# Early-fusion block: reading the embedding's input in its order in SBUF and sorting the columns in ScalarE's copy

## The chip, the cores and the metric

The kernel runs on one NeuronCore of a Trainium2 chip. The metric is the device time of one execution in microseconds; three executions of the kernel before gave 6502.01, 6504.26 and 6509.55 us, so the time before is their median, 6504.26 us.

## The reference

Four batches of an image-like series `x` (4 x 64 channels x 128 time steps x 64 variables) are cut along time into 16 overlapping patches (16 steps long, 8 apart, the end padded with the last step), each patch is Fourier transformed and projected with `W` to 64 features, and 512 text tokens are put behind the 1024 tokens. Two layers follow (relative-position attention, and attention over a product-key memory), both added to the residual. Cut to what matters here:

```python
x_emb = x_emb @ W.T
return x_emb.reshape(B, V * N, -1)          # tokens: variable-major, patch-minor
...
h = _L0_tok_ref(x, L0_tok_W)
h = jnp.concatenate([h, txt], axis=1)       # (4, 1536, 64)
h = h + attention(layernorm(h));  h = h + product_key_attention(layernorm(h))
```

What matters is the order of the tokens: token number = v * 16 + n, with v the variable (64 of them) and n the patch (16 of them).

## The kernel before, in words

The program has two parts. The **opening** makes the tokens, keys and values of all four batches and stores them in DRAM. The **main part** then walks 48 tiles of 128 tokens through both layers; its order is written out by hand (`row`, `pipelined`), every engine walks the same list, and GpSimd gathers table rows for it with indirect DMAs (L508).

The change lies in the opening. The Fourier transform and `W` are folded into one weight `wtok` (two times 64 channels on the 128 partitions, 8 steps, 64 features). A batch of `x` lies in SBUF in `xin[par]` as it lies in DRAM: on each partition 128 time steps by 64 variables, time outermost; partitions 64 to 127 hold the same data 8 steps later. Time is n * 8 + p (patch n, step p within the stride). TensorE makes the embedding with 8 steps p, and for each p two products of 512 columns (L535), summed over p in two PSUM banks; every float32 product stands in the trace as two TensorE instructions, so there are 32 instructions a batch.

Then, one batch after another and mostly one engine after another: ScalarE copies the embedding from PSUM to `embT` (L830); TensorE transposes it into token rows (L541); ScalarE copies these (L834), having put the text tokens beside them (L832), for which it waits for `staged_free`, that is, until GpSimd's four stores of the batch before have landed; VectorE normalizes twice (L991 to L1036); TensorE transposes (L548), ScalarE copies (L837), TensorE makes keys (L553) and values (L557), and then begins the embedding of the next batch, as soon as `x_in[par]` says that its input has landed. SyncE issues the loads of `x` two batches ahead, into two buffers (L411 to L414, behind `tok_made`). GpSimd issues the four stores (L487, L489, L491, L493). The main part begins when the last stores have landed.

Of the kernel before, what the change touches and what calls it, by code (L numbers as in the profile page):

```python
# [12 lines left out]
ACT = mybir.ActivationFunctionType  # L13
AX = mybir.AxisListType

P = 128
B, C, T, V = 4, 64, 128, 64
PATCH, STRIDE = 16, 8
NPATCH = (T + STRIDE - PATCH) // STRIDE + 1
FREQ = PATCH // 2 + 1  # L20
D = 64
# [3 lines left out]
NTOK = V * NPATCH // P  # L25
# [6 lines left out]
BANK = 512  # L32
# [196 lines left out]
def program(nc, a, out):  # L229
# [10 lines left out]
    with ExitStack() as ctx:  # L240
# [7 lines left out]
        ps = ctx.enter_context(nc.psum_tensor("ps", [P, 8 * BANK], F32))  # L248
# [17 lines left out]
        xin = [union[:, i * T * V:(i + 1) * T * V] for i in range(2)]  # L266
# [41 lines left out]
        embT = kT[0:D, 3, 0:NTOK * P]  # L308
# [8 lines left out]
        wtok = pko[:].rearrange("p h d -> p (h d)")[:, 0:PATCH // 2 * D].rearrange("p (a d) -> p a d", d=D)  # L317
# [60 lines left out]
        def stand(eng):  # L378

            eng.sem_inc(passed, 1)  # L380
# [134 lines left out]
        def _(pe):  # L515

            pe.wait_ge(weights_in, 16 * N_LOADS)
            for c in range(C * D // BANK):
                last = pe.matmul(ps[0:PATCH, c * BANK:(c + 1) * BANK], dft[:], w18[:, c * BANK:(c + 1) * BANK],
                                 start=True, stop=True)  # L520
# [3 lines left out]
            with pe.Fori(0, B // 2) as i:  # L524
                for par in range(2):
                    b = i * 2 + par

                    pe.wait_ge(x_in[par], i * 48 + 48)
                    pe.wait_ge(k_kept, b + 1)
                    pe.wait_ge(tok_kept, b + 1)  # L530
                    xv = xin[par].rearrange("k (n p v) -> k p v n", p=STRIDE, v=V)
                    vs = BANK // NPATCH
                    for p in range(STRIDE):
                        for k in range(V // vs):
                            last = pe.matmul(ps[0:D, k * BANK:(k + 1) * BANK], wtok[:, p, :], xv[:, p, k * vs:(k + 1) * vs, :],  # L535
                                             start=(p == 0), stop=(p == STRIDE - 1))
                    last.then_inc(emb_made, 1)
                    pe.wait_ge(emb_kept, b + 1)
                    stand(pe)
                    for k in range(NTOK):  # L540
                        last = pe.transpose(ps[:, k * D:(k + 1) * D], embT[:, k * P:(k + 1) * P], ident[0:D, 0:D])  # L541
                    last.then_inc(tok_made, 1)

                    pe.wait_ge(v_kept, b + 1)
                    pe.wait_ge(ln_made, b + 1)
                    stand(pe)
                    for k in range(NT):
                        last = pe.transpose(ps[0:D, (2 + k // 4) * BANK + (k % 4) * P:(2 + k // 4) * BANK + (k % 4 + 1) * P],  # L548
                                            ln_n[:, k, :], ident[:])
                    last.then_inc(xT_made, 1)  # L550
                    pe.wait_ge(xT_kept, b + 1)
                    for c in range(3):
                        last = pe.matmul(ps[:, (5 + c) * BANK:(6 + c) * BANK], wk2[:], xTs[:, c * BANK:(c + 1) * BANK],  # L553
                                         start=True, stop=True)
                    last.then_inc(k_made, 1)
                    for k in range(NT):
                        last = pe.matmul(ps[:, 2 * BANK + k * D:2 * BANK + (k + 1) * D], xTs[:, k * P:(k + 1) * P], wv[:],  # L557
                                         start=True, stop=True)
                    last.then_inc(v_made, 1)
# [3 lines left out]
            def walk_pe(plan, b, at):  # L563
                def score_bank(use):

                    _, _, last = use
                    if last:
                        pe.wait_ge(freed[last[0]], at(last[0], last[1]))
                    elif plan is not OPENING:
                        pe.wait_ge(freed["act"], at("act", 0))  # L570
                        pe.wait_ge(freed["dve"], at("dve", 0))
                        stand(pe)

                def turned_bank(key):

                    _, bank, last = plan.t[key]
                    if last is not None:
                        pe.wait_ge(turned_kept, at("t", last + 1))
                    elif plan is not OPENING:
                        pe.wait_ge(turned_kept, at("t", 0))  # L580
                    return T_ps[bank]
# [235 lines left out]
        def _(act):  # L817
# [9 lines left out]
            act.activation(wtok_p[:, 2048:4096], ps[0:PATCH, 2048:4096], ACT.Copy).then_inc(wtok_made, 1)  # L827
            with act.Fori(0, B) as b:
                act.wait_ge(emb_made, b + 1)
                act.activation(embT, ps[0:D, 0:NTOK * P], ACT.Copy).then_inc(emb_kept, 1)  # L830
                act.wait_ge(staged_free, b + 1)
                act.activation(h0s[:, NTOK:, :], txts[:, bass.ds(b, 1)].rearrange("p b t d -> p (b t) d"), ACT.Copy)  # L832
                act.wait_ge(tok_made, b + 3)
                act.activation(h0s[:, 0:NTOK, :].rearrange("p t d -> p (t d)"), ps[:, 0:NTOK * D],  # L834
                               ACT.Copy).then_inc(tok_kept, 1)
                act.wait_ge(xT_made, b + 2)
                act.activation(xTs, ps[0:D, 2 * BANK:5 * BANK], ACT.Copy).then_inc(xT_kept, 1)  # L837
                act.wait_ge(k_made, b + 1)
                act.activation(kst, ps[D:P, 5 * BANK:8 * BANK], ACT.Identity,
                               bias=bk2[D:P, 0:1]).then_inc(k_kept, 1)  # L840

            def walk_act(plan, b, at):
# [84 lines left out]
                for step in plan.order:  # L927
# [22 lines left out]
                    elif kind == "sim":  # L950
                        for i, (n, bank, _) in enumerate(plan.s[step]):
                            act.wait_ge(scores_ready, at("s", n + 1))
                            act.activation(sim[:].rearrange("p (q i) k -> p q i k", i=4)[:, :, i, :],
                                           S_ps[:, bank * BANK:bank * BANK + 4 * NKEY].rearrange("p (q k) -> p q k", q=4),
                                           ACT.Copy).then_inc(freed["act"], 1)
                    elif kind == "build":
                        keep_build(*step[1:])
                    elif kind == "apply":
                        keep_applied(*step[1:])
                    elif kind == "soft":  # L960
                        act.wait_ge(exp_asked, b * NT + t + 1)
                        act.activation(fin[:], fin[:], ACT.Exp).then_inc(exp_made, 1)
                    elif kind == "index":
                        keep_index(t)
                    elif kind == "mix":
                        keep_mix(*step[1:])
                    elif kind == "mixT":
                        keep_turned_mix(*step[1:])
                    elif kind == "turnv":
                        keep_values(t)  # L970
                    elif kind == "carry":
                        for p in range(PAIRS):
                            n = GROUP * sum(("mixT", NT, g) in plan.t for g in range(p, GROUPS, PAIRS))
                            act.activation(kT[:, p, 0:P].rearrange("p (q r) -> p q r", q=4)[:, :, 0:n],
                                           kT[:, p, S:S + P].rearrange("p (q r) -> p q r", q=4)[:, :, 0:n], ACT.Copy)
                        act.activation(kT[:, PAIRS:, 0:P], kT[:, PAIRS:, S:S + P], ACT.Copy)
                    elif kind == "wo":
                        copy_bank(step, pko[:].rearrange("p h d -> p (h d)"))
# [384 lines left out]
```

## Time and profile before

| | before |
|---|---|
| median of 3 runs | 6504.26 us (6502.01 to 6509.55) |
| the profiled execution's own time | 6501.67 us |
| its span, first to last instruction | 6499.7 us |
| granted TensorE clock, mean over the span | 0.879 of full speed |
| TensorE matmul, busy | 5079.1 us (78%) |
| TensorE weight load, busy | 3941.8 us (61%) |
| VectorE, busy | 4553.4 us (70%) |
| ScalarE, busy | 2764.9 us (43%) |
| GpSimd, busy | 4413.6 us (68%) |

The busy times overlap, so they don't add up to the span. The profiled execution spends 6501.67 - 6499.7 = 2.0 us outside its span. The granted clock is a share of TensorE's full 2.4 GHz; 0.50 is 1.2 GHz. Matmul instructions are pipelined: the duration of one is longer than the distance from its start to the next one's start (its pitch), and it is the pitch that a row of instructions costs. The starts of the weight loads ("PEld") show the pitch directly.

### The profile page before, as it was taken

Reading aid. Unit: us, or ns where it says so; the run is one execution under the profiler, and the core shown is the slowest. Engines: PE = TensorE matmul, PEld = TensorE weight load, DVE = VectorE, ACT = ScalarE, POOL = GpSimd, SP = SyncE. Lnnn points to the kernel's source line nnn. Section 1 sums busy time; section 2 is a strip of 40 time slices with the busy share of each in tenths; the row PEclk is TensorE's granted clock in tenths of the full one; section 3 lists DMA queues with packets and bytes.
Section 4 is the critical chain, followed back from the end, with each engine's and each line's share of the span. In section 5 each row is a group of like instructions: output and inputs, shape, how many; then the busy total and the mean of one; then the engine's idle time right before and its main releaser. Section 6 shows DMA issues by size and latency. Waiting matters only on the chain.

```text
span 6499.7 us, 150729 instructions
## 1 busy us (share of the span) xinstructions
PE 5079.1 (78%) x47144; PEld 3941.8 (61%) x47144; DVE 4553.4 (70%) x16861; ACT 2764.9 (43%) x8051; POOL 4413.6 (68%) x4629
## 2 busy tenths in 40 slices
PE   4557777888888867788888777788888777778867
PEld 1235666666666656666676566666667666666656
DVE  1357767777776776777777776777777767677752
ACT  0023334444554434444555433444555443444434
POOL 0007777777777677777777677777777677777774
PEclk8768788899998888999999888999999878899978
DMA  5212332332332323233333233332323323323321
GB/s 108 48 27 78 93 95 80 94 95 81 98 95 78 89 81 94 82 92 94 85 94 89 78 94 85 89 93 84 95 80 94 90 80 93 94 80 93 92 78 49
DMA packets 298018, 554.00 MB, mean 85 GB/s; under 512 B 115572, under 2 KB 119668, under 8 KB 296692
## 3 DMA queue, kind: packets, MB, share of 16 engines
q0 software_dynamic: 149024, 308.58, 18.1%
q1 hardware_dynamic: 148214, 235.64, 11.9%
q8 instruction: 414, 6.78, 0.4%
q14 instruction: 366, 3.00, 0.2%
HBM read 535.73 MB, written 8.13 MB: 84 GB/s over the span
## 4 chain that ended last, share of the span: by engine, by line
POOL 44%; PE 22%; issue 18%; DVE 7%; ACT 3%; DVEq 2%; DMA 2%; SPq 0%; POOLq 0%; ACTq 0%
POOL union L508 44%; PE ps L628 4%; PE ps L761 4%; PE ps L656 2%; PE ps L640 2%; PE ps L535 2%; PE ps L746 1%; PE ps L611 1%; PE ps L780 1%; PE ps L624 1%; ACT union L856 1%; DVE rowpart L1094 1%; PE ps L675 1%; ACT union L864 1%; DVEq L1097 1%
## 5 line engine op out<-in xcount | busy, mean ns | idle before, releaser
L508 POOL DMA_INDIRECT union<-in_kv,index x4608 | 4399.9, 955 | 1700.6 <-issue 1629.5
L864 ACT ACTIVATE union<-ps 128x512 f32<-128x512 f32 (+3 forms) x1344 | 676.4, 551 | 1233.8 <-PE ps L640 1229.9
L856 ACT ACTIVATE union<-ps,rowmax 128x512 f32<-128x512 f32 (+3 forms) x1344 | 847.6, 641 | 157.4 <-DVE rowmax L1098 141.3
L1094 DVE TENSOR_REDUCE rowpart<-ps 128x1 f32<-128x512 f32 (+3 forms) x1216 | 728.3, 642 | 211.3 <-PE ps L628 171.5
L640 PEld LDWEIGHTS ps<-ident,union 128*128 128x128 f32 x4800 | 596.7, 148 | 320.0 <-issue 315.9
L761 PE MATMUL ps<-spread,union 128*128 128x128 f32 x6144 | 726.9, 280 | 11.0 <-ACT union L864 6.3
L761 PEld LDWEIGHTS ps<-spread,union 128*128 128x128 f32 x6144 | 714.0, 196 | 16.4 <-issue 12.3
L780 PE MATMUL ps<-union,band 128*32 128x128 f32 x9216 | 377.5, 314 | 421.4 <-DMA union<-in_kv,index 419.9
L640 PE MATMUL ps<-ident,union 128*128 128x128 f32 x4800 | 666.0, 285 | 24.4 <-ACT union L856 13.2
L746 PE MATMUL ps<-union 64*128 64x128 f32 x6144 | 485.3, 300 | 184.6 <-ACT union L864 99.2
L628 PE MATMUL ps<-kT,q2T 128*128 128x512 f32 (+3 forms) x1344 | 617.2, 587 | 2.8 <-ACT union L856 2.8
L656 PE MATMUL ps<-union,v 128*64 128x128 f32 (+1 forms) x9600 | 594.7, 295 | 30.1 <-ACT spread L894 20.2
L611 PE MATMUL ps<-kfeat,union 128*128 128x512 f32 (+3 forms) x1440 | 581.3, 549 | 13.3 <-ACT union L856 13.3
L746 PEld LDWEIGHTS ps<-union 64*128 64x128 f32 x6144 | 418.1, 203 | 263.3 <-issue 263.2
L780 PEld LDWEIGHTS ps<-union,band 128*32 128x32 f32 x9216 | 289.0, 125 | 458.8 <-issue 443.6
L894 ACT ACTIVATE spread<-ps 128x512 f32<-128x512 f32 x768 | 416.9, 594 | 352.6 <-PE ps L746 350.0
L656 PEld LDWEIGHTS ps<-union,v 128*64 128x64 f32 (+1 forms) x9600 | 435.7, 125 | 128.3 <-issue 40.0
L1081 DVE COPY_PREDICATED ps<-upper,ps 128x128 f32<-128x128 int32 x192 | 56.0, 291 | 481.6 <-PE ps L611 481.6
L611 PEld LDWEIGHTS ps<-kfeat,union 128*128 128x128 f32 x1440 | 270.3, 211 | 186.7 <-issue 141.1
L624 PE MATMUL ps<-kT,q2T 128*128 128x128 f32 x768 | 223.1, 379 | 190.0 <-DVE scratch_v L1061 116.6
L1234 DVE TENSOR_REDUCE picked<-scratch_v 128x32 f32<-128x1600 f32 x192 | 349.4, 1820 | 15.3 <-issue 0.4
L1232 DVE TENSOR_TENSOR scratch_v<-scratch_v,ps 128x1600 f32<-128x1600 f32 x192 | 349.7, 1821 | 14.6 <-issue 0.4
(182 smaller groups left out, 7421.8 us busy)
## 6 DMA issues: line engine op xcount, KB each, us to landing
union<-in_kvd SPq DMA_DIRECT2D x768, 256.0 KB
union<-in_kv,index POOLq DMA_INDIRECT x4608
union<-in_x SPq DMA_DIRECT2D x4, 2048.0 KB, 13.1
union<-in_x SPq DMA_DIRECT2D x4, 1920.0 KB, 21.9
rot<-in_c_rot SPq DMA_DIRECT2D x48, 128.0 KB
xt<-xT_scratch SPq DMA_DIRECT2D x48, 32.2 KB
h_scratch<-kT POOLq DMA_DIRECT2D x4, 384.0 KB, 12.8
xT_scratch<-kT POOLq DMA_DIRECT2D x4, 384.0 KB, 3.5
```

What stands on the lines that cost most here:

```text
L508: pool.indirect_dma_start(rows[n % RING][:, s, :], None, a["kv"], bass.IndirectOffsetOnAxis(index[t % 2][:, at:at + 1], 0),).then_inc(gath ...
L611: last = pe.matmul(S_ps[:, c:e], qfeat[:, q:q + P], kfeat[:, c:e], start=True, stop=True)
L628: last = pe.matmul(S_ps[:, at_s:at_s + w], q2T[t % 2][:, h, :], kT[:, h // 2, c:c + w], start=True, stop=True)
L640: last = pe.transpose(bank[:, c:c + P], probs[i][:, g * BANK + c:g * BANK + c + P], ident[:])
L656: last = pe.matmul(bank[o:o + (DH1 if kind == "rel" else DH2), 0:P], val, probsT[:, j * P:(j + 1) * P], start=(m < ways), stop=(m + ways > ...
L746: last = pe.matmul(banks[i][:, g * P:(g + 1) * P], low[r, g, :], high[r, g].rearrange("p a c -> p (a c)"), start=True, stop=True)
L761: last = pe.matmul(bank[:, 0:P], table[:, at_c, :], spread[:, own_c, :], start=(own_c == 0), stop=(own_c == CHUNKS - 1))
L780: last = pe.matmul(bank[width * i:width * (i + 1), 0:P], wide[:, own_at:own_at + width], rows[n % RING][:, s, :], start=(k == 0), stop=(k ...
L856: act.activation(probs[i][:, g * BANK:g * BANK + w], S_ps[:, bank * BANK:bank * BANK + w], ACT.Exp, bias=rowmax[:, i:i + 1], accum_out=tot ...
L864: act.activation(probsT[:, g * BANK:g * BANK + w], bank[:, 0:w], ACT.Copy).then_inc(turned_kept, 1)
L894: act.activation(to[:, i, k], bank_of(("build", t, e, k, i)).rearrange("p (g a c) -> p c a g", g=PART, a=4), ACT.Copy).then_inc(turned_kep ...
L1094: ins = dve.tensor_reduce(rowmax[:, i:i + 1] if len(blocks) == 1 else rowpart[:, i, n:n + 1], S_ps[:, c:c + columns_of(u, g)], AX.X, ALU.m ...
```

## The change

In the embedding the columns of each product are no longer picked in the order of the tokens. Before, a product reads for its 512 columns 32 variables and for each of them the 16 patches, which lie 512 elements apart. After, it reads 8 patches and for each of them the 64 variables, which lie side by side. PSUM is written without gaps in both. The order within PSUM is therefore patch-major now, and ScalarE's one copy a batch (L830) sorts: it reads PSUM with a step of 64 elements and writes `embT` without gaps, in the order of the tokens.

```diff
-                    xv = xin[par].rearrange("k (n p v) -> k p v n", p=STRIDE, v=V)
-                    vs = BANK // NPATCH
+                    xv = xin[par].rearrange("k (n p v) -> k p n v", p=STRIDE, v=V)
+                    ns = BANK // V
                     for p in range(STRIDE):
-                        for k in range(V // vs):
-                            last = pe.matmul(ps[0:D, k * BANK:(k + 1) * BANK], wtok[:, p, :], xv[:, p, k * vs:(k + 1) * vs, :],
+                        for k in range(NPATCH // ns):
+                            last = pe.matmul(ps[0:D, k * BANK:(k + 1) * BANK], wtok[:, p, :], xv[:, p, k * ns:(k + 1) * ns, :],
                                              start=(p == 0), stop=(p == STRIDE - 1))
...
-                act.activation(embT, ps[0:D, 0:NTOK * P], ACT.Copy).then_inc(emb_kept, 1)
+                act.activation(embT.rearrange("d (v n) -> d v n", n=NPATCH), ps[0:D, 0:NTOK * P].rearrange("d (n v) -> d v n", v=V), ACT.Copy).then_inc(emb_kept, 1)
```

The number of products (8 times 2), their size, the waits and the semaphores are the same on both sides.

## Rows read from the trace of the kernel before

**Rows 1.** Page, part 4: the chain that ended last, by line.

```profile
POOL union L508 44%; PE ps L628 4%; PE ps L761 4%; PE ps L656 2%; PE ps L640 2%; PE ps L535 2%; PE ps L746 1%; PE ps L611 1%; PE ps L780 1%; PE ps L624 1%; ACT union L856 1%; DVE rowpart L1094 1%; PE ps L675 1%; ACT union L864 1%; DVEq L1097 1%
```

**Rows 2.** Chain in order of time, opening: start us, us, what.

```profile
23.87 13.84 PE ps L519 x16
...
48.35 22.23 DMA union<-in_x
70.80 27.77 PE ps L535 x32
...
137.59 27.71 PE ps L535 x32
...
201.52 27.71 PE ps L535 x32
...
267.46 27.71 PE ps L535 x32
```

**Rows 3.** Line L535: its matmuls, duration ns min/median/max, first and last start.

```profile
L535 PE MATMUL ps<-union,pko x128: 1037/1037/1113, 70.8 to 294.1; 128*64 128x512 f32 x128
```

**Rows 4.** Windows, TensorE: length, busy (x), PEclk, DMA share, GB/s.

```profile
25.00:30.00 5.00, 5.00 (x7) 1.00 0.00 0
...
137.50:140.50 3.00, 3.00 (x5) 0.50 0.02 4
141.00:165.00 24.00, 24.00 (x29) 1.00 0.07 16
...
6454.00:6456.50 2.50, 2.50 (x9) 1.00 0.00 0
```

**Rows 5.** Timeline, L535's weight loads: start us, us, instruction [idle before].

```profile
75.16 0.20 PEld L535 LDWEIGHTS ps<-union,pko 128*64 128x64 f32 x1 [0.66 <-issue]
76.02 0.15 PEld L535 LDWEIGHTS ps<-union,pko 128*64 128x64 f32 x1 [0.66 <-issue]
...
141.03 0.15 PEld L535 LDWEIGHTS ps<-union,pko 128*64 128x64 f32 x1 [0.66 <-issue]
...
205.81 0.15 PEld L535 LDWEIGHTS ps<-union,pko 128*64 128x64 f32 x1 [0.66 <-issue]
...
270.89 0.15 PEld L535 LDWEIGHTS ps<-union,pko 128*64 128x64 f32 x1 [0.66 <-issue]
```

**Rows 6.** Timeline, weight loads of L553 (keys, 512 gapless columns), batches 1 and 2.

```profile
194.02 0.19 PEld L553 LDWEIGHTS ps<-kT,wk 64*128 64x128 f32 x1 [0.24 <-issue]
194.45 0.19 PEld L553 LDWEIGHTS ps<-kT,wk 64*128 64x128 f32 x1 [0.24 <-issue]
...
258.83 0.33 PEld L553 LDWEIGHTS ps<-kT,wk 64*128 64x128 f32 x1 [0.52 <-issue]
259.68 0.33 PEld L553 LDWEIGHTS ps<-kT,wk 64*128 64x128 f32 x1 [0.52 <-issue]
```

**Rows 7.** Windows of L553 alone: length, PE busy, PEld busy, PEclk, DMA share, GB/s.

```profile
193.00:195.00 2.00, 1.94 (x5) 0.97 (x6) 1.00 0.22 49
256.90:262.40 5.50, 5.44 (x6) 1.83 (x6) 0.50 0.34 71
```

**Rows 8.** Timeline, weight loads of L628, main part (512 gapless columns, 128 partitions).

```profile
6455.24 0.19 PEld L628 LDWEIGHTS ps<-kT,q2T 128*128 128x128 f32 x1 [0.24 <-ACT union L856]
6455.67 0.19 PEld L628 LDWEIGHTS ps<-kT,q2T 128*128 128x128 f32 x1 [0.24 <-issue]
```

**Rows 9.** Timeline, ScalarE, first batch's copy of the embedding.

```profile
98.59 1.02 ACT L830 ACTIVATE kT<-ps 64x1024 f32<-64x1024 f32 x1 [57.23 <-PE ps L535]
```

**Rows 10.** Groups by line and form, ScalarE: busy us, mean ns, idle before.

```profile
L894 ACT ACTIVATE spread<-ps 128x512 f32<-128x512 f32 x768 | 416.9, 594 | 352.6 <-PE ps L746 350.0 <-issue 2.7
...
L919 ACT ACTIVATE vT<-ps 64x64 f32<-64x64 f32 x288 | 59.5, 207 | 0.0
...
L837 ACT ACTIVATE kT<-ps 64x1536 f32<-64x1536 f32 x4 | 5.8, 1444 | 95.4 <-PE ps L548 95.4
```

**Rows 11.** Timeline, GpSimd: the last store of the first batch.

```profile
139.26 1.06 POOL L493 DMA_DIRECT2D v_scratch<-sim  x1 [3.93 <-DVE sim L1038]
```

## Prediction

> **What bounds the kernel now.** I read the page first. Its chain says that the main part decides most of the time: GpSimd's gathers at L508 alone are 44% of it. The changed products at L535 stand in the same chain with 2% [rows 1], which is small but is on the path, not beside it. So the second view is that chain in order of time, for the opening. It shows L535 once per batch, four pieces of 27.7 us with 32 instructions each [rows 2], together 110.9 us. Nothing else covers them: while they run, ScalarE idles until they are done (57.23 us before the first copy, released by L535) [rows 9], and what comes after hangs on that copy. The opening is one chain of engines that wait for each other, and the main part starts behind it, so a microsecond off a burst of L535 should be a microsecond off the end, unless a load or a store takes its place.
>
> The third view is the one that decides: what limits L535 itself. The pitch in a burst is (27.71 - 1.04) / 31 = 0.860 us per instruction of 512 columns [rows 2, 3]. The granted clock is 0.50 (1.2 GHz) at the start of the second burst and 1.00 (2.4 GHz) from 141 us on [rows 4], and neither the pitch nor the duration follows: min and median duration over all 128 are the same 1037 ns [rows 3]. The weight loads do follow it: 0.20 us before the rise, 0.15 us after it [rows 5]. So the array got twice as fast in mid-burst and the products did not. For a product whose 512 columns lie side by side the trace has both levels: L553 has a pitch of 259.68 - 258.83 = 0.85 us at 0.50 and of 194.45 - 194.02 = 0.43 us at 1.00 [rows 6, 7]. L628, which reads all 128 partitions as L535 does, has 6455.67 - 6455.24 = 0.43 us at 1.00 [rows 8, 4]. L535 differs from these by its input: consecutive columns lie 512 elements apart. The reader is to see that at full clock L535 runs at half the speed of its neighbours, and at the low clock at theirs (0.860 against 0.85).
>
> I take from this that the input's step sets the pitch at full clock. The Trainium skill, page "Advanced Engine Details and Errata", section "SBUF Cachelines", says that SBUF is read in lines of 16 bytes, and that full speed needs at least two hits on a line; a step of 512 float32 values has one. By that rule, the trace agrees: half speed where the array is fast, no loss where it is slow. It states no figure for the loss, and the sum below doesn't use it.
>
> **The change part by part.**
>
> *The products.* Their number, size, weights, waits and PSUM writes stay. Only the input's order changes, to 8 runs of 64 elements side by side. At the low clock nothing is to be had: 0.860 becomes 0.853 at best, which is what the 16 products at L519 show ((13.84 - 1.06) / 15, a duration taken as close to that of L535) [rows 2]. At full clock 0.860 becomes 0.43. How long each burst stays at the low clock I read from the first weight load of 0.15 us: 76.02 - 70.80 = 5.2 us, 141.03 - 137.59 = 3.4, 205.81 - 201.52 = 4.3, 270.89 - 267.46 = 3.4 [rows 2, 5], together 16.4 us. A burst is 32 x 0.860 = 27.5 us, four are 110.1, so 93.7 us run at full clock. Times 0.430 / 0.860 that saves 46.9 us; the low part saves 16.4 x 0.007 / 0.860 = 0.1. Each burst would last some 15 to 16 us instead of 27.7. Sum for the products: -47.0 us.
>
> Bounds: where the clock rises relative to a burst will change, since all but the first begin earlier. With 2 to 7 us at the low clock in each, the saving is 4 x (27.5 - 7) / 2 = 41 to 4 x (27.5 - 2) / 2 = 51 us.
>
> *ScalarE's copy.* It takes 1.02 us for 1024 elements [rows 9] and stands on the same chain, four times. What it costs with a step of 64 elements across two banks no row shows. Without gaps ScalarE needs (1444 - 1017) / 512 = 0.834 ns per further element [rows 9, 10], so 512 elements are 1017 - 427 = 590 ns and 64 are about 216. L894 reads PSUM with a step of 128 elements and takes 594; L919 reads it with a step of 8 and takes 207 [rows 10]. Neither pays for its step. I take 0. The upper bound is by the only row in which a step costs, L535: a factor of 2 per element, 1024 x 0.834 = 0.85 us a copy, 3.4 us in all. Below nothing it can't go, as the copy has the same elements and the same output order. The Trainium skill, same page, section "PSUM Cachelines", speaks against this edit: PSUM has lines of 8 bytes, and a pattern with gaps slows matmuls significantly. It names matmuls, whose PSUM writes stay gapless; if it held for ScalarE, it would be the 3.4 us bound, but the two rows with a step disagree with that. The sum would be -43.6 instead of -47.0.
>
> *What comes earlier, and what might then be late.* The next input: the first batch's load is the piece of 22.23 us that ends at 70.6 [rows 2]; the second batch's stands right behind it in the queue, so by the same rate it is in by about 93 (an estimate), and its burst would begin at about 137.59 - 11 = 126. Later loads are issued behind the transposes of two batches before, so they move earlier with them and keep more than 50 us against some 22 needed. The stores: ScalarE's text copy waits for the last store of the batch before, which GpSimd issues at 139.26 [rows 11]. Even if it needs 5 us, it lands at 144.3, while the shortened second burst would end at 137.59 + 15.5 = 153 (both moved alike). Cover of 9 us is left; were it gone, only the difference would be lost. Layer norms on VectorE, the copies and the transposes keep their length; some of the products at L553 fell into full clock and some not (6 instructions at 0.43 or 0.85) [rows 6, 7], which shifts each batch by up to 2 us either way. I take 0 and 4 us either way over all.
>
> *The main part* has the same instructions and the same data and starts 47 us earlier. The three runs spread by 7.5 us; I take 4 us either way.
>
> **Sum.** The profiled execution took 6501.67 us (span 6499.7 and 2.0 around it). 6501.67 - 47.0 + 0 = 6454.7. The median of the runs lies 2.6 above that execution, so 6504.26 - 47.0 = 6457.3; I say 6457.
>
> **The rivals.**
>
> *No change, 6501 to 6506 us (chance 0.06).* Something other than the step holds L535 at 0.86, such as its 64-column weights. For it: L519 reads without gaps and has a pitch of 0.853 in a window printed with clock 1.00 [rows 2, 4]. Against: L535's weight loads take 0.20 us up to 75.16 and only then 0.15 [rows 5], so the clock rose within the first burst, and a 1.00 printed for the time before it is no grant that I trust: L519 may as well have run at 0.50, where 0.85 us is the pitch of gapless columns [rows 6, 7]. With the low clock throughout, the change would give 4 x 32 x 0.007 = 0.9 us, and 0 to 3.4 us for the copy go against it.
>
> *Half of it, about 6481 us (0.05).* Each product now makes 8 jumps between its runs of 64, and the first burst shares SBUF with the second batch's load. If the pitch came out midway, at 0.645, the saving is 93.7 / 4 = 23.4. For it: no row has this pattern. Against: 512 jumps cost 0.86 - 0.43 = 0.43 us, so 0.84 ns each, and 8 of them would be 7 ns.
>
> *Slower, above 6517 us (0.02).* The sorting copy becomes the price. It decides from the point where four copies cost 47 + 13 = 60 us more, that is 15 us each, or 16 times their present length. For it: it reads 64 x 16 with two PSUM banks in turn, which no row has. Against: L894 and L919.
>
> *The forecast, 6457 us, has 0.87.*
>
> **How the numbers follow.** Its own range is the saving of 41 to 51, the copy's 0 to 3.4, 4 us for the other products' clock and 4 for the main part, which together seldom all fall on one side: 6448 to 6468. The other cases hold 0.13, so this range nearly serves as the whole; I widen the upper end by 2. A measurement of this kernel can tell about 0.2%, 13 us, from no change. Faster by more than that: 0.87 + 0.05 = 0.92; within: 0.06; slower: 0.02.
>
> **What would show it right or wrong.** In the profile of the changed kernel, L535 should have a median duration near that of a gapless 512-column product at full clock, its weight loads a pitch of 0.43 us once they take 0.15 us, and its four bursts some 15 to 17 us in the chain. L830 should stay near 1.02 us. ScalarE's wait for L535 should fall from 57.23 to about 46 us in the first batch. The distance from the end of the opening to the end of the span should stay within some 4 us. The prediction is wrong if the pitch stays above 0.5 us at full clock, if L830 grows to several microseconds, if a wait for the input or for the stores appears between batches, or if the main part grows by what the opening gives.

## The result and the profile after

The changed kernel takes 6456.38 us (median of 4 runs, 6454.52 to 6459.95) against 6503.14 us (median of 4, 6495.32 to 6509.55) for the kernel before: ratio 0.9928, 95% interval 0.9912 to 0.9944, so 46.8 us faster. Timed again on another occasion, the same kernel gave 6452.95 against 6498.06 us, ratio 0.9934 (0.9920 to 0.9948).

The profiled execution took 6458.21 us with a span of 6456.2 us; the one of before 6501.67 and 6499.7. The span is 43.5 us shorter, and this difference can be followed piece by piece.

The products themselves, line L535 of the changed kernel (duration in ns as min/median/max, and who waited). It answers to [rows 3]:

```profile
L535 PE MATMUL ps<-union,pko x128: 592/592/1113, 71.0 to 248.7; 128*64 128x512 f32 x128
...
  ACT kT L830: 103.0, 4
```

The median duration fell from 1037 to 592 ns; ScalarE waits 103.0 us for the four bursts. In the timelines of the first and the second burst one sees the pitch change with the length of the weight loads now (start us, us, instruction, idle before), which it did not in [rows 5]:

```profile
72.76 0.23 PEld L535 LDWEIGHTS ps<-union,pko 128*64 128x64 f32 x1 [0.62 <-issue]
73.61 0.23 PEld L535 LDWEIGHTS ps<-union,pko 128*64 128x64 f32 x1 [0.62 <-issue]
...
74.62 0.14 PEld L535 LDWEIGHTS ps<-union,pko 128*64 128x64 f32 x1 [0.29 <-issue]
75.05 0.14 PEld L535 LDWEIGHTS ps<-union,pko 128*64 128x64 f32 x1 [0.29 <-issue]
...
126.69 0.23 PEld L535 LDWEIGHTS ps<-union,pko 128*64 128x64 f32 x1 [0.62 <-issue]
127.55 0.23 PEld L535 LDWEIGHTS ps<-union,pko 128*64 128x64 f32 x1 [0.62 <-issue]
...
129.32 0.14 PEld L535 LDWEIGHTS ps<-union,pko 128*64 128x64 f32 x1 [0.29 <-issue]
129.75 0.14 PEld L535 LDWEIGHTS ps<-union,pko 128*64 128x64 f32 x1 [0.29 <-issue]
```

The granted clock of the same stretches (windows of TensorE: length, busy, PEclk, DMA share, GB/s):

```profile
71.00:73.50 2.50, 2.50 (x3) 1.00 1.03 210
74.20:85.00 10.80, 10.80 (x27) 1.00 0.95 197
125.00:128.00 3.00, 3.00 (x5) 0.50 0.00 0
129.00:140.00 11.00, 11.00 (x27) 1.00 0.10 22
```

In the second burst the starts are 0.86 us apart at 0.50 and 0.43 at 1.00: the pitch follows the clock. The first burst shows the same step, from 0.85 us to 0.43, and the same step in the weight loads, from 0.23 us to 0.14, but the profile prints 1.00 for both of its stretches. A 1.00 printed as early as that is therefore no proof of the full clock.

The chain of the changed kernel in order of time (start us, us, what), beside [rows 2]:

```profile
71.00 15.38 PE ps L535 x32
...
114.50 5.48 PE ps L553 x6
...
125.00 15.65 PE ps L535 x32
...
168.41 5.48 PE ps L553 x6
...
178.91 16.01 PE ps L535 x32
...
222.66 5.48 PE ps L553 x6
...
233.16 16.19 PE ps L535 x32
...
277.08 5.48 PE ps L553 x6
...
289.26 4.00 DMA v_scratch<-sim
```

The bursts add up to 63.2 us against 110.9, 47.7 less. The last store of the opening starts at 289.26 us; in the kernel before the same row of its chain is this one, 43.9 us later:

```profile
333.16 4.01 DMA v_scratch<-sim
```

So 3.8 us of the 47.7 were given back within the opening. They are in the keys, L553: in the changed kernel all four batches take 5.48 us, while before two did and two took about two thirds of it:

```profile
193.06 3.44 PE ps L553 x6
...
322.90 3.58 PE ps L553 x6
```

21.9 - 18.0 = 3.9 us (before: 5.48 + 3.44 + 5.48 + 3.58). What follows the start of the last store lasts 6499.7 - 333.16 = 6166.5 us before and 6456.2 - 289.26 = 6166.9 us after: between these two executions, nothing of the gain lies in the main part. That the two agree to 0.4 us is luck: in the profile of the second timing the same distance is 6447.4 - 290.82 = 6156.6 us. The sorting copy costs nothing that can be seen (timeline, against [rows 9]): still 1.02 us, and its wait is 12.5 us shorter.

```profile
86.41 1.02 ACT L830 ACTIVATE kT<-ps 64x1024 f32<-64x1024 f32 x1 [44.75 <-PE ps L535]
```

### The profile page after: what moved, and what is told of

The parts are those of the page before. It is cut to its first block, busy times and chain, and to the rows that moved or that the text cites. A ratio compares the mean times of both kernels' runs of the same rounds, so it can differ in the third digit from the quotient of the medians.

```text
span 6456.2 us, 150729 instructions
## 1 busy us (share of the span) xinstructions
PE 5018.6 (78%) x47144; PEld 3928.2 (61%) x47144; DVE 4552.8 (71%) x16861; ACT 2765.5 (43%) x8051; POOL 4413.7 (68%) x4629
## 4 chain that ended last, share of the span: by engine, by line
POOL 48%; issue 20%; PE 18%; DVE 7%; ACT 2%; DVEq 2%; DMA 1%; SPq 0%; POOLq 0%; ACTq 0%
POOL union L508 48%; PE ps L628 3%; PE ps L761 3%; PE ps L656 2%; PE ps L640 1%; PE ps L611 1%; PE ps L780 1%; PE ps L746 1%; PE ps L535 1%; DVE rowpart L1094 1%; PE ps L624 1%; PE ps L675 1%; ACT union L856 1%; DVEq L1097 1%; DMA union<-in_kv,index 1%
## 5 line engine op out<-in xcount | busy, mean ns | idle before, releaser
L628 PE MATMUL ps<-kT,q2T 128*128 128x512 f32 (+3 forms) x1344 | 609.3, 580 | 2.9 <-ACT union L856 2.9
```

Source lines behind the costliest of these rows:

```text
L628: last = pe.matmul(S_ps[:, at_s:at_s + w], q2T[t % 2][:, h, :], kT[:, h // 2, c:c + w], start=True, stop=True)
```

## The experiments

### The products alone

The copy goes back to its old form; the columns stay unsorted, so the tokens come out in another order.

```diff
-act.activation(embT.rearrange("d (v n) -> d v n", n=NPATCH), ps[0:D, 0:NTOK * P].rearrange("d (n v) -> d v n", v=V), ACT.Copy)
+act.activation(embT, ps[0:D, 0:NTOK * P], ACT.Copy)
```

> The products read runs of 64, ScalarE's copy stays gapless as before, so the columns are not sorted into the order of the tokens (that step is left out and the rows are embedded in another order). Theory of the prediction (all of the gain is in the products, the sorting costs nothing): bursts of L535 of 15 to 16.5 us in the chain, L830 at 1.02 us, and the time of the changed kernel, 6456 us, within 4. Rival (the sorting has a price hidden in the result): up to 3.4 us faster than the changed kernel, 6453, and L830 shorter than there; it can't be, if L830's duration is the same 1.017 us in both traces, unless the price lies outside the instruction.

6453.07 us against 6497.91 before, ratio 0.9937 (0.9921 to 0.9954), beside 0.9928 and 0.9934 for the changed kernel. The bursts take 16.94, 15.66, 16.00 and 16.17 us, the first a little over the expected 16.5. Its group on ScalarE (busy us, mean ns):

```profile
L830 ACT ACTIVATE kT<-ps 64x1024 f32<-64x1024 f32 x4 | 4.1, 1017 | 104.5 <-PE ps L535 104.5
```

1017 ns without sorting, and 1017 with it (all four copies of the changed kernel). No part of the gain or of a loss is seen in the copy: the gain is in the products.

### The copy alone

The reverse: products as before, the sorting copy (which scrambles the tokens here).

```diff
-act.activation(embT, ps[0:D, 0:NTOK * P], ACT.Copy)
+act.activation(embT.rearrange("d (v n) -> d v n", n=NPATCH), ps[0:D, 0:NTOK * P].rearrange("d (n v) -> d v n", v=V), ACT.Copy)
```

> The products as before the change, the copy reads PSUM with a step of 64 elements as after it (this scrambles the tokens: their order is not restored). Theory of the prediction: no change, 6503 us within 4; L830 1.02 us, bursts of L535 27.7 us. Rival (the sorting costs): L830 up to 1.87 us each and 3.4 us slower.

6499.28 us against 6497.91, ratio 1.0001 (0.9992 to 1.0011). The interval reaches to 0.11%, so it can't exclude the upper bound of 3.4 us (0.05%); the duration does:

```profile
L830 ACT ACTIVATE kT<-ps 64x1024 f32<-64x1024 f32 x4 | 4.1, 1017 | 150.7 <-PE ps L535 150.7
```

A step of 64 elements in PSUM, over two banks, is free for ScalarE's copy.

### Which property of the pattern costs: runs of 2 and of 4

The columns of a product are read as pairs (then as fours) of neighbours with a jump of 512 elements after each; the copy sorts accordingly.

```diff
-xv = xin[par].rearrange("k (n p v) -> k p n v", p=STRIDE, v=V)
+xv = xin[par].rearrange("k (n p a c) -> k p a n c", p=STRIDE, a=V // 2, c=2)   # c=4 in the second
...
-act.activation(embT.rearrange("d (v n) -> d v n", n=NPATCH), ps[0:D, 0:NTOK * P].rearrange("d (n v) -> d v n", v=V), ACT.Copy)
+act.activation(embT.rearrange("d (a c n) -> d a c n", a=V // 2, c=2),
+               ps[0:D, 0:NTOK * P].rearrange("d (a n c) -> d a c n", n=NPATCH, c=2), ACT.Copy)
```

> Only the order of the columns within a product differs from the changed kernel: runs of 2 elements side by side, then a jump of 512 elements, so half of all neighbours are jumps. ScalarE's copy sorts accordingly. Theory A (what counts is whether two neighbouring columns share a short line of SBUF, 16 bytes by the Trainium skill, page 'Advanced Engine Details and Errata', section 'SBUF Cachelines', which asks for two hits on a line): pitch 0.43 us at full clock, bursts of 15 to 16.5 us. Theory B (every jump costs, 0.43 us / 512 = 0.84 ns each): 256 jumps, pitch 0.43 + 0.215 = 0.645 us, bursts of 21 to 22 us. Theory C (any pattern that isn't one long run loses): 0.86 us, 27.7 us.

> As the run with runs of 2, with runs of 4 elements and jumps of 512 elements between them (128 jumps). Theory A (two hits on a line of 16 bytes): pitch 0.43 us at full clock. Theory B (0.84 ns a jump): 0.43 + 0.107 = 0.54 us, bursts of 18 to 19 us.

Single executions of 6455.17 us (the kernel before on the same occasion: 6497.91) and 6449.24 us (6491.28), as fast as the changed kernel; the bursts are 15.6 to 16.2 us long. Weight loads with runs of 2, first burst, at full clock:

```profile
80.05 0.13 PEld L535 LDWEIGHTS ps<-union,pko 128*64 128x64 f32 x1 [0.30 <-issue]
80.48 0.13 PEld L535 LDWEIGHTS ps<-union,pko 128*64 128x64 f32 x1 [0.30 <-issue]
```

The pitch is 0.43 us with 256 jumps as with 8 (and with runs of 4). A jump after each pair costs nothing that can be seen; theory B is out, and so is C. The prediction's rival of half the gain used theory B for its price of a jump, 0.84 ns, and that price doesn't exist.

### A step of 2, a step of 4

Within the run of 64 variables, every second or every fourth first.

```diff
-xv = xin[par].rearrange("k (n p v) -> k p n v", p=STRIDE, v=V)
+xv = xin[par].rearrange("k (n p a c) -> k p n c a", p=STRIDE, a=V // 2, c=2)   # c=4 in the second
...
+act.activation(embT.rearrange("d (a c n) -> d a c n", a=V // 2, c=2),
+               ps[0:D, 0:NTOK * P].rearrange("d (n c a) -> d a c n", c=2, a=V // 2), ACT.Copy)
```

> As the changed kernel, but within each run of 64 variables first the even, then the odd ones: a step of 2 elements (8 bytes), no two neighbours side by side. Theory A (shared line of 16 bytes, two hits on it): pitch 0.43 us at full clock, bursts of 15 to 16.5 us. Theory B (every step that isn't 1 costs 0.84 ns): 512 of them, pitch 0.86 us, bursts of 27.7 us. If only far steps cost (theory D): 0.43 us, and a step of 4 would give 0.43 too.

> As the changed kernel, but within each run of 64 variables every fourth one: a step of 4 elements (16 bytes), all within the same 256 bytes. Theory A (shared line of 16 bytes): one hit on a line, pitch 0.86 us at full clock, bursts of 27.7 us. Theory D (only far steps cost, as the 2048 bytes of the kernel before): pitch 0.43 us, bursts of 15 to 16.5 us.

6455.42 us with a step of 2, 6500.02 us with a step of 4, one execution each (the kernel before on the same occasions: 6497.91 and 6491.28 us, the latter from 6487.09 to 6500.14). The weight loads, step 2 and then step 4:

```profile
80.09 0.13 PEld L535 LDWEIGHTS ps<-union,pko 128*64 128x64 f32 x1 [0.32 <-issue]
80.54 0.13 PEld L535 LDWEIGHTS ps<-union,pko 128*64 128x64 f32 x1 [0.32 <-issue]
```

```profile
79.87 0.16 PEld L535 LDWEIGHTS ps<-union,pko 128*64 128x64 f32 x1 [0.74 <-issue]
80.77 0.16 PEld L535 LDWEIGHTS ps<-union,pko 128*64 128x64 f32 x1 [0.74 <-issue]
```

0.45 us and 0.90 us, each some 5% above what theory A expected. The bursts of the step of 4 are 29.0 us long, where 27.7 was expected. No two columns are side by side in either, and both stay within 256 bytes; between 8 and 16 bytes of step the whole loss appears. Nearness as such is no help (theory D is out).

### Pairs within a line and across two

Is it the distance to the neighbour, or a line with fixed edges? A line here is a stretch of SBUF that is read as a whole. Steps 1 to 7 of the sum over p read pairs, in the first product elements 4a+1 and 4a+2, in the second 4a+3 and 4a+4. The result is not the embedding: 480 of 512 columns are read, in another order.

```diff
+if p == 0:
+    pe.matmul(ps[0:D, k * BANK:(k + 1) * BANK], wtok[:, p, :], xv[:, p, k * ns:(k + 1) * ns, :], start=True, stop=False)
+    continue
+pairs = xv[:, p, :, 1 + 2 * k:61 + 2 * k].rearrange("k n (a c) -> k a n c", c=4)[:, :, :, 0:2]
+last = pe.matmul(ps[0:D, k * BANK:k * BANK + 480], wtok[:, p, :], pairs, start=(p == 0), stop=(p == STRIDE - 1))
```

> Seven of the eight steps p read 480 columns a product as pairs of neighbouring elements with a jump of 512 after each pair; in the first of the two products each pair lies within one 16-byte line (elements 4a+1 and 4a+2), in the second it lies across two (4a+3 and 4a+4). The columns are not the embedding's, and 32 of each 512 columns get only step p = 0. Theory A (lines of 16 bytes, two hits wanted): 0.40 us for the first product's instructions (480/512 of 0.43) and about 0.81 us for the second's. Theory A' (only the distance to the neighbour counts, up to 8 bytes it is free): 0.40 us for both.

One execution, 6472.51 us against 6498.06 before. The first of the products with pairs, and the weight loads of the pairs in the first burst, once they have become short:

```profile
74.28 2.71 PE L539 MATMUL ps<-union,pko 128*64 128x480 f32 x4
...
74.79 0.13 PEld L539 LDWEIGHTS ps<-union,pko 128*64 128x64 f32 x1 [0.28 <-issue]
75.20 0.13 PEld L539 LDWEIGHTS ps<-union,pko 128*64 128x64 f32 x1 [0.28 <-issue]
75.99 0.15 PEld L539 LDWEIGHTS ps<-union,pko 128*64 128x64 f32 x1 [0.66 <-issue]
76.81 0.15 PEld L539 LDWEIGHTS ps<-union,pko 128*64 128x64 f32 x1 [0.66 <-issue]
77.23 0.13 PEld L539 LDWEIGHTS ps<-union,pko 128*64 128x64 f32 x1 [0.27 <-issue]
```

In these traces a weight load starts together with the product before the one that it serves: the first weight load of L539 starts at 73.42 us, its first product at 74.28, together with the second load. Counted in this way from the beginning of the burst, the instruction from 74.79 to 75.20 is the second half of the first product (pairs within a line), and the two from 75.20 to 75.99 and 76.81 are the second product (pairs across). 0.41 us against 0.79 and 0.82: the same pairs, shifted by two elements, cost double, though the distance to the neighbour is the same in both. So the lines have fixed edges: with a step of 2 shared and a step of 4 not, this fits edges every 16 bytes, as theory A says, and theory A' is out.

### Steps of 8 and 16

```diff
-xv[:, p, k * ns:(k + 1) * ns, :],
+xv[:, p, k * ns:(k + 1) * ns, :].rearrange("k n (a c) -> k n c a", c=8 << k),
```

> The first product of each p reads with a step of 8 elements, the second with a step of 16, both within runs of 64; the columns are not sorted back to the tokens' order. The step of 4 had a pitch of 0.90 us, that of 512 has 0.86. Theory A alone (every column a line of its own): 0.86 to 0.90 us for both. Rival (once lines aren't shared, nearness costs extra): 0.90 for a step of 8 too, falling towards 0.86 as the step grows.

6496.06 us against 6498.06 before (one execution; the columns are not sorted back). The weight loads, counted in the same way from the beginning of the burst:

```profile
74.73 0.20 PEld L535 LDWEIGHTS ps<-union,pko 128*64 128x64 f32 x1 [0.66 <-issue]
75.65 0.20 PEld L535 LDWEIGHTS ps<-union,pko 128*64 128x64 f32 x1 [0.71 <-issue]
76.57 0.15 PEld L535 LDWEIGHTS ps<-union,pko 128*64 128x64 f32 x1 [0.71 <-issue]
...
80.98 0.15 PEld L535 LDWEIGHTS ps<-union,pko 128*64 128x64 f32 x1 [0.70 <-issue]
81.84 0.15 PEld L535 LDWEIGHTS ps<-union,pko 128*64 128x64 f32 x1 [0.70 <-issue]
82.75 0.16 PEld L535 LDWEIGHTS ps<-union,pko 128*64 128x64 f32 x1 [0.76 <-issue]
83.67 0.16 PEld L535 LDWEIGHTS ps<-union,pko 128*64 128x64 f32 x1 [0.76 <-issue]
```

The first two intervals shown, 74.73 to 76.57, are the step of 8 while the weight loads still take 0.20 us, as they do at the low clock: 0.92 us each. Once the loads take 0.15 us, the step of 16 has 0.86 (80.98 to 81.84) and the step of 8 has 0.91 and 0.92 (to 83.67).

So the steps 4, 8, 16 and 512 have 0.90, 0.92, 0.86 and 0.86 us: the steps of 4 and 8 lose 5 to 7% on top of the doubling. None of these four pitches changes where the weight loads become shorter; only the pitches of shared lines do. The rival's direction holds for 8 to 16, but not for 4 to 8. Why isn't settled.

### What the gain is worth once the bursts are covered

Theory: a burst costs its length only because it stands alone on the path. TensorE takes the next batch's embedding right after the transposes, while VectorE normalizes; each engine waits only for the store whose buffer it overwrites. Once with the changed products and copy, once with those of before. In both, the loops over the batches are also written out; the diff is cut to what matters.

```diff
+            embed(0)                         # the products of one batch, waiting for x_in and tok_kept
+            for b in range(B):
...
                 last.then_inc(tok_made, 1)
+                if b + 1 < B:
+                    embed(b + 1)
                 pe.wait_ge(v_kept, b + 1)
                 pe.wait_ge(ln_made, b + 1)
...
-                act.wait_ge(staged_free, b + 1)
+                act.wait_ge(h0_stored, b * 16)   # and xT_stored, k_stored, v_stored where each buffer is written, for b > 0
```

> The changed kernel with the next batch's embedding moved ahead on TensorE, into the 22 us in which it waits for VectorE's layer norms; the waits for the stores of the batch before are split by store, so that each engine waits only for the one whose buffer it overwrites. Theory of the prediction (a burst costs its length only because it stands alone on the path): three of four bursts vanish from the chain, 15.7 + 16.0 + 16.2 = 47.9 us less than the changed kernel, about 6409 us; the time may come out up to 6 us above that where the wait for a store or for the second batch's input (in by about 93 us, asked for at 89) shows in its place. Rival (the path is only shifted: the stores and the loads of x were hidden behind the burst and now end last): less than 30 us.

> The same move ahead, but with the products and the copy of the kernel before. Theory of the prediction: a burst of 27.7 us stands in a gap of about 22 us, so some 6 us of each of three bursts and all of the first stay on the path; against the move with gapless products it loses 12 + 3 x 6 = 30 us, about 6439 us: the change is worth less (some 30 us instead of 47) once the bursts are covered. Rival (the strided reading costs nothing more once it is beside other work): only the first burst's 12 us, about 6421 us.

| | median | ratio to before | last store starts |
|---|---|---|---|
| before (same chip) | 6491.28 us | | |
| moved ahead, gapless | 6391.81 us | 0.9841 (0.9828 to 0.9854) | 232.91 us |
| moved ahead, with gaps | 6418.11 us | 0.9888 (0.9873 to 0.9903) | 252.51 us |

The move with gapless products beats both kernels: its interval lies below that of the changed kernel in either timing. The expected times, 6409 and 6439 us, were worked out from a kernel before of about 6503 us, and here it takes 6491.28, so the differences count and not the times: that 6418.11 is near the rival's 6421 says nothing for the rival. In the opening it gains 289.26 - 232.91 = 56.4 us on the changed kernel, more than the 47.9 of three bursts. The chain of the moved gapless kernel:

```profile
90.60 15.61 PE ps L533 x32
...
112.82 5.48 PE ps L556 x6
...
124.91 15.52 PE ps L533 x32
140.43 4.74 issue
...
149.53 3.06 PE ps L556 x6
```

The embedding (L533 here) still stands in this view, but behind it TensorE waits for VectorE ("140.43 4.74 issue"): it isn't what ends the wait. The load of the second batch is in the chain too, ahead of 90.60, where the input came some 2 us after TensorE was free for it; the 3.57 us in which TensorE waits for VectorE behind that burst cover it. The surplus over the three bursts is in three places. The copy of the embedding, some 1.2 us with the handing over, now runs beside the keys and values, three times; and the keys (L556) take 3.06 and 3.86 us in two batches instead of 5.48, together 4.0 us; the first batch's transposes (L551) take 1.53 us instead of 2.75. That makes 47.9 + 3.6 + 4.0 + 1.2 = 56.7, against the measured 56.4.

The chain with gaps, moved ahead:

```profile
101.17 27.69 PE ps L533 x32
128.86 1.45 PE ps L551 x12
...
131.83 2.84 PE ps L556 x6
134.67 2.62 PE ps L560 x24
...
138.84 27.69 PE ps L533 x32
```

The expected 30 us between the two came out as 26.3 in the medians and 252.51 - 232.91 = 19.6 in the profiled openings, between the theory's 30 and the rival's 12. The rival is wrong all the same: up to the transposes, the first batch loses 19.0 us (12.6 by its own burst, 6.4 by the second one sticking out of the gap), and the two other bursts stick out by 7.4 and 6.8 us, together 33.2. What the theory left out is a gain behind each burst. TensorE goes from the burst to the transposes without a pause there, its granted clock is 1.00 (windows: length, PE, PEld, DVE, ACT and POOL busy, PEclk, DMA share, GB/s), and the keys and values run in less time than with gapless products (L556 2.84 us instead of 5.48, 3.06 and 3.86, L560 2.62 instead of 5.01, and L551 1.45 instead of 1.53, 2.74 and 2.76):

```profile
128.00:138.00 10.00, 8.33 (x52) 5.67 (x50) 0.67 (x1) 4.42 (x4) 1.08 (x2) 1.00 0.19 40
```

The same stretch of the gapless one:

```profile
109.00:123.40 14.40, 12.09 (x45) 8.69 (x46) 0.71 (x2) 4.41 (x4) 1.07 (x2) 0.57 0.32 66
```

The two further batches show the same: 1.00 with gaps, and 0.64 and 0.62 without. From the transposes to the next burst (in the third batch, to the end of its last transposes) the kernel with gaps needs 5.2, 3.8 and 4.7 us less, together 13.7, and 33.2 - 13.7 = 19.5, against the 19.6 of the openings. So the slower products bought back some of their price in clock. That the missing pause keeps the clock up is argued from these two traces; no run changes the pause alone. The period from burst to burst is 138.84 - 101.17 = 37.7 us with gaps and 124.91 - 90.60 = 34.3 without. The profiled executions themselves differ by 6408.63 - 6392.62 = 16.0 us. The 6.7 us between the medians' difference and the openings' lie in executions that were not profiled, and stay open (the four runs with gaps spread over 12 us).

### The changed kernel again

> The changed kernel again, in five rounds, to have it beside the embedding moved ahead with the same number of rounds: 0.993 of the kernel before, so the move ahead (0.984) is worth about 0.9% more.

6452.95 us against 6498.06, ratio 0.9934 (0.9920 to 0.9948); the move ahead, at 0.9841 of the kernel before, is 0.9% more (0.9841 / 0.9934 = 0.9906).

## Why the prediction was right

*The place.* L535 was on the path alone, and what its bursts lost came off the end: -47.7 us in the bursts, -43.9 in the opening, -43.5 in the span.

*The mechanism.* The step that carried it all was "the array got twice as fast in mid-burst and the products did not". It is shown by changing one thing at a time: runs of 2 and runs of 4 are as fast as no gap at all and a step of 2 nearly so (0.45 us), a step of 4 is as slow as one of 512, and pairs across a line's edge are slow where pairs within it are fast. What counts is how many consecutive columns fall into the same 16 bytes. The Trainium skill, page "Advanced Engine Details and Errata", section "SBUF Cachelines", states lines of 16 bytes with two hits wanted on each; by that rule, all these runs agree. The price in these runs is a factor of 2.0 to 2.1 at full clock (0.86 to 0.92 us against 0.43) and of 1.01 to 1.08 at half (0.86 to 0.92 against 0.853).

*The sum.* 47.0 us was forecast. The bursts gave 47.7, and the low-clock parts that they imply (twice the burst less 27.5: 3.3, 3.8, 4.5 and 4.9 us) add up to 16.5 against 16.4. That the sums agree so closely is luck: burst by burst the forecast had 5.2, 3.4, 4.3 and 3.4, and in the profile of the second timing the bursts (16.34, 16.13, 16.24 and 16.30 us) imply 20.1. The median time was forecast at 6457 and came out at 6456.4, and that is luck in part too: the profiled execution was forecast at 6454.7 and took 6458.21, and the second timing gained 45.1 us where the first gained 46.8. What the runs bear out is a gain of 43 to 47 us, by the mechanism that was forecast.

*A reading.* The 57.23 us of ScalarE's idle time in [rows 9] are not all the burst's: ScalarE was idle from 98.59 - 57.23 = 41.36 us on, and the burst begins at 70.80. No term of the sum rests on it.

*The copy.* Taken at 0, measured at 1017 ns with the step of 64 and without. The Trainium skill, same page, section "PSUM Cachelines", names matmuls, and the prediction kept its rule to them; for ScalarE's read no run here shows a price.

*What took back part of the gain.* The keys at L553 cost 3.9 us more than before, with a granted clock of 0.50 in all four batches (before: 0.50, 0.80, 0.50 and 0.78); the prediction had 4 us either way for them and took 0. Of six profiled executions with bursts under 17 us (the embedding not moved ahead) five have a mean duration of L553 of 1083 or 1084 ns and one 999 (the products alone); the four with bursts over 27 us have 803 to 904 ns. So this is likely not chance but a second, small effect of a shorter burst on the clock behind it; that is not shown, and how it comes about was not tried.

*The rivals.* "No change" rested on L519, which reads gapless columns at 0.853 us under a printed clock of 1.00, and on the 64-column weights. The changed products have the same weights and a pitch of 0.43 us, and in their first burst 1.00 is printed over a pitch of 0.85 us as well, while the weight loads take 0.23 us and not yet 0.14: the weight loads were the better witness of the clock. "Half of it" rested on a price for a jump and on the load that shares SBUF with the first burst. Jumps are free in these runs, and the first burst reaches 0.43 us at a DMA share of 0.95. The sorting copy would have had to take 16 times as long and took the same. Between the bursts of the changed kernel neither a load of `x` nor a store came into the chain.

## What to carry to other kernels

Compare the pitch of a product at full clock with that of a gapless one of the same width: where it is double at full clock and equal at the low one, look at the order in which it reads its input. It need not be gapless: for float32 two consecutive columns within the same aligned 16 bytes are enough, so an order can be chosen that also suits what follows, and a sort can ride on ScalarE's copy out of PSUM. Before a burst is made faster, ask whether it could be moved into another engine's time: here that took 56 us out of the opening where the faster reading had taken 44, and with it the faster reading was worth 16 to 26 us instead of 43 to 47.

## What the runs showed of the hardware that was not expected

The loss is not the same for all steps: 0.90 us for 4 elements, 0.92 for 8, 0.86 for 16 and for 512, and the step of 8 shows 0.92 at the low clock too. Behind the slower products, with no pause between them and the transposes, TensorE's granted clock was 1.00, behind the gapless ones, with a pause of 3.6 to 5.5 us, 0.57 to 0.64; this gave back a part of what the slower products cost (2.84 us for the keys instead of 3.06 to 5.48). The pause as the cause is likely, not shown.
